# Spectral product of an FFT convolution: whole-chunk scaling on VectorE, partition-group copies on ScalarE and GpSimd, unrolled steps

### Which function is being tuned?

```python
def _L3_conv_ref(x, kernel_re, kernel_im, bias):
    kernel = kernel_re + 1j * kernel_im             # (32 out, 32 in, 64, 33)
    x_ = jnp.fft.rfftn(x, s=(64, 64)).astype(kernel.dtype)
    y_ = jnp.einsum('oihw,bihw->bohw', kernel, x_)  # one 32x32 product per frequency
    y = jnp.fft.irfftn(y_, s=(64, 64))
    return y + bias

x = x + _L0_conv_ref(_gn(x), ...)
x = x + _L1_conv_ref(_gn(x), ...)
x = x + _L2_conv_ref(_gn(x), ...)
x = x + _L3_conv_ref(_gn(x), L3_conv_kernel_re, L3_conv_kernel_im, L3_conv_bias)
```

### Which lines change?

VectorE scales a whole chunk of 128 partitions in two instructions into one of four dense buffers of three planes: one multiplication for the real and imaginary planes, one for the negated plane. ScalarE then copies partition groups 0 and 1, GpSimd groups 2 and 3, each with all three planes, into the block-diagonal buffer. VectorE instead of ScalarE moves the result of each mix from PSUM. The block-diagonal buffers become three; the space of the fourth holds the four dense ones. All loops of the stage, on all engines, are unrolled in the program, with the Nyquist moves in steps 9 to 16 and the symmetrise pieces in steps 20 to 29, after the spreading of the step on GpSimd and after the move on VectorE. Two small VectorE instructions ahead of the stage go away.

```diff
@@ -175,13 +175,17 @@
         by_h = work[:, 8192:8192 + C * 4 * PADK]
         w2_m = work[:, 12544:16640]
-        diag = [work[:, i * CHUNK_T * PLANES:(i + 1) * CHUNK_T * PLANES] for i in range(4)]
+        diag = [work[:, i * CHUNK_T * PLANES:(i + 1) * CHUNK_T * PLANES] for i in range(3)]
+        XS = CHUNK_T * 3 * B
+        spare = work[:, 3 * CHUNK_T * PLANES:4 * CHUNK_T * PLANES]
+        scaled = [spare[:, i * XS:(i + 1) * XS] for i in range(4)]
         w3_m = [w2_m[:, 1024 * i:1024 + 1024 * i] for i in range(4)]
         spec9 = conv_m[:, 0:16 * XT]
...
@@ -351,6 +355,22 @@
         def chunk(c):
             return spec[:, ds(c * CHUNK, CHUNK)]
+        STEPS = NCHUNK + 1
+        def chunk_of(s_):
+            return s_ if s_ < 4 else s_ - 1
+        def columns_of(s_):
+            return spec9 if s_ == 4 else chunk(chunk_of(s_))
+        def spread(copy, s_, m, *func):
+            src = scaled[s_ % 4][C * m:C * m + C, :].rearrange("p (n b) -> p n b", b=B)
+            dst = diag[s_ % 3][C * m:C * m + C, :].rearrange("p (n q b) -> p n q b", q=HM, b=B)[:, :, m, :]
+            return copy(dst, src, *func)
         def low_result(t, m, half):
...
@@ -575,38 +595,25 @@
                     add_low(nc.gpsimd.tensor_tensor, t, m, half).then_inc(l2_pool_added, 1)
             pool.wait_ge(l2_pool_added, HM * 2)
             nc.gpsimd.memset(diag[2], 0.0).then_inc(diag_zeroed, 1)
-            pool.wait_ge(sq_summed, 4)
-            nc.gpsimd.memset(diag[3], 0.0).then_inc(diag_zeroed, 1)
-            pool.wait_ge(diag_zeroed, 4)
-            pool.wait_ge(l2_added, L2_ADDED)
-            pool.wait_ge(stat3, STAT3)
-            for s_ in range(5):
-                if s_ == 4:
-                    pool.wait_ge(mix_done, 1)
-                columns_ = spec9 if s_ == 4 else chunk(s_)
-                positive(nc.gpsimd.tensor_tensor, s_ % 4, 3, columns_, rstd).then_inc(pos_pool, 1)
-                negated(nc.gpsimd.tensor_tensor, s_ % 4, 3, columns_, neg_rstd).then_inc(pos_pool, 1)
-            with pool.Fori(1, NCHUNK // 8 + 1) as q:
-                for i in range(4):
-                    pool.wait_ge(mix_done, q * 4 + (i - 2))
-                    positive(nc.gpsimd.tensor_tensor, (i + 1) % 4, 3, chunk(q * 4 + i), rstd).then_inc(pos_pool, 1)
-                    negated(nc.gpsimd.tensor_tensor, (i + 1) % 4, 3, chunk(q * 4 + i), neg_rstd).then_inc(pos_pool, 1)
-            pool.wait_ge(nyq_moved, 8)
-            pool.wait_ge(y_moved, NCHUNK // 2)
-            for n in range(NCHUNK - 4 * (NCHUNK // 8 + 1)):
-                c = 4 * (NCHUNK // 8 + 1) + n
-                pool.wait_ge(mix_done, c - 2)
-                positive(nc.gpsimd.tensor_tensor, (c + 1) % 4, 3, chunk(c), rstd).then_inc(pos_pool, 1)
-                negated(nc.gpsimd.tensor_tensor, (c + 1) % 4, 3, chunk(c), neg_rstd).then_inc(pos_pool, 1)
-                if n < 10:
-                    if n:
-                        pool.wait_ge(sym_pool, n)
-                    symmetrise_step(nc.gpsimd.tensor_tensor, 1, n // 5, t_pool, n % 5).then_inc(sym_pool, 1)
+            pool.wait_ge(diag_zeroed, 3)
+            for s_ in range(STEPS):
+                pool.wait_ge(scaled_ready, 2 * s_ + 2)
+                if s_ >= 3:
+                    pool.wait_ge(mix_done, s_ - 2)
+                for m in (2, 3):
+                    spread(nc.gpsimd.tensor_copy, s_, m).then_inc(spread_pool, 1)
+                if 20 <= s_ < 30:
+                    k = s_ - 20
+                    if k == 0:
+                        pool.wait_ge(nyq_moved, 8)
+                        pool.wait_ge(y_moved, NCHUNK // 2)
+                    else:
+                        pool.wait_ge(sym_pool, k)
+                    symmetrise_step(nc.gpsimd.tensor_tensor, 1, k // 5, t_pool, k % 5).then_inc(sym_pool, 1)
             pool.wait_ge(y_moved, NCHUNK)
             pool.wait_ge(sym, 10)
             pool.wait_ge(sym_pool, 10)
-            pool.wait_ge(pos_pool, 2 * NCHUNK + 2)
             with pool.Fori(2, NG) as j:
                 pool.wait_ge(a_done, j * 8)
...
@@ -854,23 +861,20 @@
             keep_warm(WARM_NORM, cm["ident"])
-            def mix(s_, slot, bank, weights_in, y_needed, starts=True):
-                pe.wait_ge(w3_in[slot], weights_in)
-                pe.wait_ge(pos_ready, s_ * 3 + 3)
-                pe.wait_ge(pos_pool, s_ * 2 + 2)
-                pe.wait_ge(neg_ready, s_ * 3 + 3)
-                if y_needed is not None:
-                    pe.wait_ge(y_moved, y_needed)
-                tiles(w3_m[slot], diag[slot], bank, mix_done, starts)
-            for i in range(4):
-                mix(i, i, i, 16, None, starts=False)
-            pe.wait_ge(stat3, STAT3)
-            mix(4, 0, 4, 32, None)
-            with pe.Fori(1, NCHUNK // 4) as q:
-                for i in range(4):
-                    mix(q * 4 + (i + 1), (i + 1) % 4, i, q * 16 + (16 if i < 3 else 32), q * 4 + (i - 3))
+            def mix(s_):
+                pe.wait_ge(w3_in[s_ % 4], 16 * (s_ // 4 + 1))
+                pe.wait_ge(spread_act, 2 * s_ + 2)
+                pe.wait_ge(spread_pool, 2 * s_ + 2)
+                if s_ > 4:
+                    pe.wait_ge(y_moved, s_ - 4)
+                tiles(w3_m[s_ % 4], diag[s_ % 3], 4 if s_ == 4 else chunk_of(s_) % 4, mix_done, s_ >= 4)
+            for s_ in range(STEPS):
+                if s_ == 4:
+                    pe.wait_ge(stat3, STAT3)
+                mix(s_)
...
@@ -1110,48 +1114,25 @@
                 act.wait_ge(l2_pool_added, HM * (half + 1))
                 square(4 + 2 * half)
                 square(5 + 2 * half)
-            act.wait_ge(stat3, STAT3 - 4)
+            act.wait_ge(stat3, STAT3 - 2)
             a(rstd_in[:, 0:B], var[:, 0:B], ACT.Sqrt, bias=eps_c).then_inc(dev3, 1)
-            def negatives(s_, slot):
-                for m in range(3):
-                    act.wait_ge(pos_ready, s_ * 3 + (m + 1))
-                    negative(a, slot, m).then_inc(neg_ready, 1)
-            def move_y(c, i, need):
-                act.wait_ge(mix_done, need)
-                a(chunk(c), psum[:, i, :], ACT.Copy).then_inc(y_moved, 1)
-            def move_nyquist(t):
+            def move_nyquist(t, ri):
                 src = psum[C * t:C * t + C, 4, :].rearrange("p (k r q b) -> p r q k b", k=4, r=2, q=4)
                 dst = nyq[0:C, :].rearrange("p (r q k t b) -> p r q k t b", r=2, q=4, k=4, b=B)
-                for ri in range(2):
-                    a(dst[:, ri, :, :, t], src[:, ri], ACT.Copy).then_inc(nyq_moved, 1)
-            def full(q, with_nyquist=False):
-                for i in range(4):
-                    if with_nyquist:
-                        move_nyquist(i)
-                    negatives(q * 4 + (i + 1), (i + 1) % 4)
-                    if i == 0:
-                        move_y(q * 4 - 1, 3, q * 4 + 1)
-                    else:
-                        move_y(q * 4 + (i - 1), i - 1, q * 4 + (i + 1))
-            for i in range(4):
-                negatives(i, i)
-                if i > 0:
-                    move_y(i - 1, i - 1, i)
-            act.wait_ge(mix_done, 1)
-            negatives(4, 0)
-            with act.Fori(1, NCHUNK // 8 - 1) as q:
-                full(q)
-            full(NCHUNK // 8 - 1, with_nyquist=True)
-            with act.Fori(NCHUNK // 8, NCHUNK // 4) as q:
-                full(q)
-            move_y(NCHUNK - 1, 3, NCHUNK + 1)
+                a(dst[:, ri, :, :, t], src[:, ri], ACT.Copy).then_inc(nyq_moved, 1)
+            act.wait_ge(diag_zeroed, 3)
+            for s_ in range(STEPS):
+                act.wait_ge(scaled_ready, 2 * s_ + 2)
+                if s_ >= 3:
+                    act.wait_ge(mix_done, s_ - 2)
+                for m in (0, 1):
+                    spread(a, s_, m, ACT.Copy).then_inc(spread_act, 1)
+                if 9 <= s_ < 17:
+                    move_nyquist((s_ - 9) // 2, (s_ - 9) % 2)
...
@@ -1504,48 +1485,50 @@
                                   mybir.AxisListType.X, ALU.add))
             settle3()
             step3(v.scalar_tensor_tensor(out=var, in0=sq, scalar=ENERGY, in1=energy, op0=ALU.mult, op1=ALU.add))
-            assert n3[0] == STAT3 - 4
+            assert n3[0] == STAT3 - 2
             step3(v.scalar_tensor_tensor(out=dc, in0=mean[0:C, :], scalar=-float(H * W), in1=dc,
                                          op0=ALU.mult, op1=ALU.add))
             dve.wait_ge(dev3, 1)
-            step3(v.reciprocal(rstd, rstd_in))
             step3(v.reciprocal(rstd_bank, rstd_in))
+            assert n3[0] == STAT3
             settle3()
-            step3(v.tensor_scalar(neg_rstd, rstd, -1.0, None, ALU.mult))
-            settle3()
-            def positives(s_, slot, columns_, need):
-                if need is not None:
-                    dve.wait_ge(mix_done, need)
-                for m in range(3):
-                    positive(v.tensor_tensor, slot, m, columns_, rstd_bank).then_inc(pos_ready, 1)
-            def full(q):
```

(62 more changed lines are left out.)

### What did one profiled run look like?

How to read it: one execution, slowest core, us unless ns; L and a number is a source line. 1 busy time by engine, 2 the same in 40 slices (tenths; PEclk the granted TensorE clock), 3 DMA queues, 4 the chain that set the end, 5 groups by cost and what they waited for, 6 DMA issues and landing times.

```text
span 595.9 us, 26842 instructions
## 1 busy us (share of the span) xinstructions
PE 539.8 (91%) x10404; PEld 429.0 (72%) x10404; DVE 492.0 (83%) x1273; ACT 396.7 (67%) x897; POOL 311.3 (52%) x425
## 2 busy tenths in 40 slices
PE   3999999699999999999999999988889778999996
PEld 2333333477777777777777999987577667899995
DVE  7778977479989898989898787798899999377876
ACT  3445879767777776777778966676378966756441
POOL 7665654156666666666665302035799799121000
PEclk9999999899999999999999999999999997999999
DMA  6900000011111111111113100003158775003324
GB/s 226 383 6 0 2 2 4 14 39 44 40 40 44 38 41 44 36 44 40 40 44 103 50 2 0 0 2 85 60 151 248 213 227 158 31 1 142 141 123 159
DMA packets 21284, 45.69 MB, mean 77 GB/s; under 512 B 5104, under 2 KB 15600, under 8 KB 20352
## 3 DMA queue, kind: packets, MB, share of 16 engines
q1 hardware_dynamic: 20160, 44.97, 24.2%
q10 hardware_dynamic: 672, 0.15, 0.1%
q0 software_dynamic: 416, 0.07, 0.1%
HBM read 28.53 MB, written 8.39 MB: 62 GB/s over the span
## 4 chain that ended last, share of the span: by engine, by line
DVE 40%; PE 36%; issue 14%; ACT 6%; DVEq 2%; DMA 1%; SPq 0%; ACTq 0%
PE psum L655 8%; DVE spec L1352 8%; DVE work L338 7%; DVE spec L1344 6%; DVE spec L1355 5%; PE psum L770 5%; PE psum L909 5%; PE psum L925 5%; PE psum L786 4%; DVE small L1237 3%; PE psum L898 3%; PE psum L754 2%; ACT work L295 2%; PE psum L828 2%; DVE spec L1347 2%
## 5 line engine op out<-in xcount | busy, mean ns | idle before, releaser
L690 PE MATMUL psum<-spec,matrices 128*32 128x128 f32 x3024 | 110.0, 279 | 14.4 <-ACT spec L1016 7.5
L690 PEld LDWEIGHTS psum<-spec,matrices 128*32 128x32 f32 x3024 | 76.5, 110 | 46.6 <-ACT spec L1016 46.5
L531 POOL TENSOR_TENSOR spec<-spec 64x128 f32<-64x128 f32 x126 | 70.6, 560 | 72.1 <-DVE spec L1355 72.1
L697 PE MATMUL psum<-spec,matrices 128*32 128x128 f32 x3024 | 107.4, 274 | 0.7 <-DMA spec<-work 0.6
L697 PEld LDWEIGHTS psum<-spec,matrices 128*32 128x32 f32 x3024 | 85.6, 111 | 3.7 <-issue 3.6
L828 PE MATMUL psum<-work 128*32 128x128 f32 x2368 | 74.8, 281 | 14.8 <-ACT work L350 10.2
L655 PE MATMUL psum<-spec,matrices 128*64 128x512 f32 x384 | 86.4, 607 | 1.1 <-ACT spec L950 1.1
L828 PEld LDWEIGHTS psum<-work 128*32 128x32 f32 x2368 | 65.7, 113 | 23.7 <-issue 22.2
L338 DVE TENSOR_TENSOR work<-spec,psum 32x512 f32<-32x512 f32 x108 | 73.5, 681 | 3.8 <-PE psum L828 0.5
L509 POOL TENSOR_SCALAR spec<-image,small 32x960 f32<-32x960 f32 (+1 forms) x48 | 55.5, 1157 | 34.6 <-PE psum L655 22.0
L525 POOL TENSOR_TENSOR image<-image,spec 128x128 f32 (+1 forms) x128 | 69.4, 542 | 0.0
(11 more groups left out here) (154 smaller groups left out, 935.5 us busy)
## 6 DMA issues: line engine op xcount, KB each, us to landing
work<-w_dram SPq DMA_DIRECT2D x33, 512.0 KB, 4.2
spec<-work SPq DMA_DIRECT2D x124, 64.0 KB, 1.9
image<-x_dram SPq DMA_DIRECT2D x3, 2048.0 KB, 11.7
out_dram<-image SPq DMA_DIRECT2D x3, 2048.0 KB, 6.3
image<-x_dram SPq DMA_DIRECT2D x4, 512.0 KB, 5.8
work<-w_dram SPq DMA_DIRECT2D x1, 2048.0 KB, 7.7
out_dram<-image SPq DMA_DIRECT2D x4, 512.0 KB, 2.9
kept<-const_dram SPq DMA_DIRECT2D x1, 192.0 KB, 5.5
```

The costliest lines, as they stand in the source:

```text
L531: nc.gpsimd.tensor_tensor(straddled(h, ROWS_01, 0), *of, ALU.subtract).then_inc(lower_ready[h], 1)
L690: last = mm(psum[QUARTERS[hm], 4 * h + g, 0:HB], sv[:, g, QUARTERS[hm]], moving[hm], start=starts, stop=True)
L697: last = mm(psum[q, 4 * h + g, 0:HB], sv[:, 3 + g, q], e, start=True, stop=stops)
```

### What were the times without the change?

| what | value |
|---|---|
| time, median of 3 runs | 596.94 us (596.35 to 597.09) |
| the profiled execution: its own time, its span | 597.76 us, 595.9 us |
| mean granted TensorE clock, share of full speed | 0.988 |
| busy share of the span: TensorE, VectorE, ScalarE, GpSimd | 91%, 83%, 67%, 52% |
| the 33 mixes on TensorE: first starts, next stage starts | 434.25 us, 512.92 us |

### Faster or slower?

The kernel needs nearly the same time, 0.4% less.

The kernel after the change takes 594.8 us (median of 12 runs, 591.6 to 596.91) against 597.02 us before: a ratio of 0.996, 95% interval 0.9944 to 0.9977. That is 2.2 us faster, a third of the 7 us that were forecast. The profiled execution has a span of 592.0 us; its mixes (the 33 steps of 64 matmuls each) run from 433.98 to 508.95 us, 75.0 us, where those of before ran from 434.25 to 512.92 us, 78.7 us. The two profiled executions, 597.76 and 593.76 us, lie 4.0 us apart, more than the medians.

The account below looks back on a forecast made before the run. TensorE was to become the limit: 33 mixes in about 67.7 us plus 4 us for symmetrise pieces, so the stage falls from about 79 to 72 us, a gain of 7 us. Kernel 590.0 us, range 585.5 to 597.0.

Parts of the forecast that it names:

- the 7 us that were forecast: Whole stage of mixes: it shrinks from about 79 to 72 us, a gain of 7 us.
- the sentence that the unrolled code costs nothing: All loops of the stage: their unrolled code was assumed to add no time.
- The engines' prices: Per step of the stage: VectorE about 1.9 us; ScalarE and GpSimd 0.85 us a copy, 1.7 us each.
- The way to a slower kernel: ScalarE and GpSimd copies at 1.25 us: 2.5 us a step, stage 83 us, kernel 601 us; slower had chance 0.14.
- That TensorE becomes the limit: In the stage's steps: the other three engines fall below TensorE's 2.05 us a mix, so TensorE sets the pace.
- The sum: Stage time: about 67.7 us for 33 mixes and 4 us for symmetrise pieces, a stage of about 72 us.
- 67.7 us for the 33 mixes: TensorE in the stage: 33 mixes at 2.05 us each, in about 67.7 us.
- 4 us for the symmetrise pieces: Ten steps with symmetrise pieces on VectorE and GpSimd: 4 us on top, as the buffers ahead hide only part.

### Why the forecast of 590 us was too low

**The main cause.** Unrolling TensorE's 33 steps, called mixes, of 64 matmuls each made it run out of instructions. In the changed kernel it stood for 9.4 us without a releaser, mostly 0.3 to 1.4 us after every 126 matmuls with their weight loads, and the instruction queue moved 12 packets more than before. With TensorE's steps in a loop of four again the kernel took 590.03 us, against 594.47 us for the same kernel unrolled (in both, the matmuls of steps 5 to 32 read one fixed block, and that product is left out): 4.4 us, as much as was missing to the forecast but for 0.4 us. The gaps cost less than their 9.4 us: in the loop 3.2 us without a releaser are left, and TensorE waits 6.5 us for the copies of ScalarE and GpSimd, against 3.4 us in the changed kernel.

**The step that failed** is the sentence that the unrolled code costs nothing. It was written as an assumption beside a sum that was worked out from rows, and none of them bore on it, though the page before has the queue of instructions (25 packets in the whole kernel) and TensorE's count of 128 instructions a mix was known. In place of nothing the runs showed the 9.4 us of idle time and the 4.4 us of kernel time. The Trainium skill, "Runtime: NRT & Kernel Launch", section "Instruction fetch mechanics", says that instructions are refilled in blocks of 16 KiB or 256 instructions, that a crossing is mostly hidden, and that full unrolling is preferred to branches. This case agrees with the size of the block (12 packets more for 3072 instructions more) and not with the rest: in the changed kernel the crossing was paid in most blocks, up to 1.4 us each, and the loop was the faster form.

**Why the blocks were late.** With the weight loads cut from 512 KB to 64 KB a step, the unrolled kernel took 589.48 us, and the instruction packets were the same 16. Its idle time without releaser fell from 9.4 to 1.9 us, and from 5.3 to 1.9 us in the steps ahead of the symmetrise pieces, where little else holds TensorE up. So most of the lateness comes from moving the blocks beside the weight loads; in the changed kernel the DMA engines moved 247 GB/s between 438 and 476 us. The gaps are not waits for these weights: the loop had the full loads and ran 588 matmuls in 17.26 us without a gap. The packets in the traces show where the time goes. From 442 to 481 us of the changed kernel, TensorE went on 1.2 to 1.5 us after a packet had landed, the next packet started 1.5 to 2.6 us after that (1.9 on average) and took 0.9 to 1.4 us. These add up to 4.0 to 5.0 us, for 126 matmuls that take 3.7. With the short loads, from 441 to 476 us, a packet took about as long, 1.0 to 1.3 us, but started after 1.4 us on average. So beside the weight loads a block starts later and is not itself slower; what it waits for before it starts is not shown.

**The engines' prices** were right. VectorE was put at about 1.9 us a step and needs 1.77 (0.674 + 0.409 + 0.689); a copy of ScalarE or GpSimd was put at 0.85 us and takes 0.843 and 0.833 us, in spite of its pieces of 16 numbers. The way to a slower kernel that the forecast named, copies of 1.25 us, did not occur.

**That TensorE becomes the limit** was right, at another price. Two mixes were put at 4.09 us, which had been read while VectorE still held TensorE up a little; a few steps on, at 449.52 us, the kernel before has two in 3.76 us. Fed without a gap they take about 3.75 us (29 ns for a matmul); with the late instructions a run from gap to gap mostly takes about 4.3 us, and VectorE's old pace was 4.26 us. The new limit stood almost where the old one had been, and so a large change moved the time little.

**The sum had two more terms off, and they nearly cancel.** It put 67.7 us for the 33 mixes and 4 us for the symmetrise pieces (small steps on VectorE and GpSimd between the mixes), a stage of 72 us. In the kernel with the loop the stage takes 71.0 us, but that it comes so close is luck. TensorE is idle in it for 8.6 us, so its mixes take 62.4 us, 5 us less than was put. From 476 to 498 us, among the symmetrise pieces, it is idle for 6.5 us instead of 4, while GpSimd is busy for 20.4 of these 22 us; and 1.9 us are late blocks, while the code is read for the first time. In the changed kernel TensorE is busy for 63.1 us and idle for 11.9 us between its first mix and the end of the stage, 75.0 us in all.

**Where the 2.2 us came from.** In part from steps where TensorE had idled longest. In the kernel before it stood almost still from 491 to 494 us: VectorE had been at symmetrise pieces from 488.40 to 491.12 us and only then scaled the next chunk. The granted clock fell to half, 1.2 GHz. Two stretches of the kernel before (length, then busy time and instructions of TensorE, its weight loads, VectorE, ScalarE and GpSimd, then the granted clock as a share of full speed, and the DMA share and rate), and lines of its timeline:

```profile
491.00:494.00 3.00, 0.05 (x4) 0.06 (x8) 2.84 (x6) 1.51 (x4) 2.85 (x4) 0.83 0.81 274
494.00:498.00 4.00, 4.00 (x77) 3.80 (x81) 3.84 (x6) 1.83 (x5) 3.77 (x6) 0.50 0.07 29
```

```profile
462.81 1.96 PE L828 MATMUL psum<-work 128*32 128x128 f32 x64 [1.01 <-ACT work L350]
465.41 1.95 PE L828 MATMUL psum<-work 128*32 128x128 f32 x64 [0.64 <-ACT work L350]
468.01 1.96 PE L828 MATMUL psum<-work 128*32 128x128 f32 x64 [0.65 <-ACT work L350]
...
474.75 6.08 PE L828 MATMUL psum<-work 128*32 128x128 f32 x192 [0.23 <-POOL work L345]
...
493.95 8.27 PE L828 MATMUL psum<-work 128*32 128x128 f32 x192 [3.08 <-ACT work L350]
```

After the idle time 192 matmuls took 8.27 us, against 6.08 us for 192 some steps earlier. The kernel before with TensorE's loop unrolled and nothing else shows the same: 2.93 us idle, then 128 matmuls in 5.11 us at a granted clock of 0.57 from 494 to 498 us. Of its ten executions the two with the highest mean clock (0.997) took 595.71 and 595.9 us, the two with the lowest (0.988) 598.79 and 599.32 us. After the change TensorE's longest idle time in the stage is 1.4 us, and the granted clock is 1.00 from 474 us to the end of the stage. This gain of about 2 us was not in the sum; it is read from single profiles, and no run isolates it. Another part lies beside the Nyquist moves: there, in the kernel before, mixes started 2.6 us apart (462.81, 465.41, 468.01) while TensorE waited for ScalarE, against 2.13 us at VectorE's pace; after the change TensorE has no wait for ScalarE there.

### What carries over to other kernels?

Unrolling is a change with a price of its own: count the instructions per microsecond of the engine that is to become the limit, and see in the profile what else the DMA engines do there. An idle time without a releaser that returns after a fixed number of instructions, rather than at the edges of the work, is the sign of late instructions; put that one engine back into a loop to test it. And when a bottleneck is removed, price the next limit by a stretch in which the engine is really fed, and ask how close it stands to the old one.

### What was not expected of the hardware?

- TensorE, unrolled, was supplied with about 126 matmuls and weight loads per 4.0 to 5.0 us while the DMA engines moved 247 GB/s (438 to 476 us), and could use them up in 3.70 us. In the kernel before, unrolled on TensorE alone, the same supply cost nothing clear of noise (597.28 us against 596.82, ratio 1.0003, interval 0.9985 to 1.0022), as two mixes there take 4.26 us.
- A loop of four mixes, some 520 instructions, ran without such gaps after its first pass, and no instruction packet moved for it between 453 and 505 us.
- TensorE went on 1.2 to 1.5 us after a block's packet had landed, at each of these gaps between 442 and 481 us; a packet took about 1.1 us beside the full weight loads and beside short ones.
- Copies in pieces of 16 numbers cost ScalarE and GpSimd nearly the same, 0.84 us for 768 numbers on 32 partitions.
